# Turning half of g by DMA in a quantised feed-forward kernel, with casts, loads and scales moved between engines

### What does this kernel compute?

```python
def act_quant(x):     # per row of the last axis
    scale = 127.0 / clip(max(abs(x), axis=-1, keepdims=True), 1e-5)
    return clip(round(x * scale), -128, 127) / scale
def weight_quant(w):  # one scale for the whole matrix
    scale = 1.0 / clip(mean(abs(w)), 1e-5)
    return clip(round(w * scale), -1, 1) / scale

y = einsum('bct,bcd->bdt', x, weights[conditions])  # x 128x32x256, weights 200x32x32
h = act_quant(y) @ weight_quant(w1).T               # w1 1024x256
g = gelu(h, approximate=True)
out = x + act_quant(g) @ weight_quant(w2).T         # w2 256x1024
```

### What does the change do?

- For tiles 2 to 27, TensorE turns only the first four 128-column blocks of g, and ScalarE copies only those. GpSimd takes the constant off the other 512 columns and writes them as bf16 (g_q), and SyncE issues a DMA transposition of them straight into g_t.
- ScalarE casts y's turned integers (y_t), after the gelu of the first and third tile of a quad; before, VectorE did it. The rounding of y moves behind the copy of the turned g.
- The loads of x from quad 2 on are issued by GpSimd; stores of the middle of the run take four tiles each instead of two.
- The matrices of a quad are loaded three quads ahead instead of two, in two halves with a half-turn between them. Pair 3 is gathered directly (DIRECT 6 to 8).
- h's scale and the output's scale come from one product per pair of tiles (out_scales); y's step is taken in two instructions of one column.
- In TensorE's step the product for the next quad's pair comes ahead of down(s-4). VectorE takes a pair's scales ahead of the results of a step. The loops of SyncE, ScalarE and GpSimd are unrolled.

```diff
...
+    DIRECT = 8
     RING = 4
     TURNED = 3
+    HALVED = 2, 28
+    GROUPS = 4
+    SPLIT = 4 * P
...
+            def load_mix(quad, samples):
+                sp.wait_ge(y_ready, 2 * quad - 2)
+                for j in samples:
+                    rows = mix_dram.rearrange("(n j) c d -> j c n d", j=SPT)[j][:, QUAD * quad:QUAD * (quad + 1), :]
+                    diag = mix[quad % 2][C * j:C * j + C, :].rearrange("c (k p) -> c k p", k=QUAD)
+                    sp.dma_start(diag[:, :, C * j:C * j + C], rows).then_inc(mix_in[quad % 2], 16)
...
+            def turn_half(s, k):
+                sp.wait_ge(g_q_ready, s + 1 - HALVED[0])
+                sp.wait_ge(g_q_ready, s + 1 - HALVED[0])
+                sp.sem_inc(turn_issued, 1)
+                sp.dma_start_transpose(g_t[:, k, SPLIT:H].rearrange("p (c q) -> p c q", q=P),
+                                       g_q[:, k, :]).then_inc(g_turned_in[k], 16)
...
-            store_mix(SPT * DIRECT, 2 * QUAD * SPT).then_inc(first_stored, 16)
-            store_mix(2 * QUAD * SPT, B).then_inc(mix_stored, 16)
-            sp.wait_ge(zeros_ready, 3)
-            sp.wait_ge(first_stored, 16)
-            load_mix_pair3()
-            sp.wait_ge(x_in, 32)
-            load_x(2 * QUAD, QUAD).then_inc(x_in, 16)
+            sp.wait_ge(samples_in, 16)
+            sp.dma_start(mix_dram.rearrange("b c d -> b (c d)")[SPT * DIRECT:B, :],
+                         mix_samples[SPT * DIRECT:B, :]).then_inc(mix_stored, 16)
             sp.wait_ge(mix_stored, 16)
-            sp.wait_ge(y_ready, 2)
-            load_mix(2, 0)
-            sp.wait_ge(x_in, 48)
-            load_x(3 * QUAD, QUAD).then_inc(x_in, 16)
-            sp.wait_ge(y_ready, 4)
+            load_mix(2, range(SPT))
+            load_mix(3, range(SPT))
             turn_pair(3, 1)
-            load_mix(3, 1)
-            with sp.Fori(1, QUADS // 2 - 1) as i:
-                for parity in range(2):
-                    quad = 2 * i + parity
-                    turn_pair(2 * quad, 0)
-                    store(2 * quad - 4)
-                    sp.wait_ge(x_in, 16 * quad + 32)
-                    load_x(QUAD * (quad + 2), QUAD).then_inc(x_in, 16)
-                    turn_pair(2 * quad + 1, 1)
-                    store(2 * quad - 3)
-                    sp.wait_ge(y_ready, 2 * quad + 2)
-                    load_mix(quad + 2, parity)
-            for quad in range(QUADS - 2, QUADS):
-                for n in range(2):
-                    turn_pair(2 * quad + n, n)
-                    store(2 * quad - 4 + n)
-            for pair in range(TILES // 2 - 4, TILES // 2 - 1):
-                store(pair)
-            for tile in (TILES - 2, TILES - 1):
-                sp.wait_ge(o_free, tile + 1 + len(o_of))
-                sp.dma_start(out_rows[:, tile:tile + 1, :], x_tiles[:, tile:tile + 1, :]).then_inc(stored, 16)
-            sp.wait_ge(stored, 16 * (TILES // 2 + 1))
+            turn_half(2, 2)
+            turn_half(3, 3)
+            for quad in range(1, QUADS - 1):
+                turn_pair(2 * quad + 2, 0)
+                if quad >= 2:
+                    store(QUAD * (quad - 2), QUAD)
+                if quad + 3 < QUADS:
+                    load_mix(quad + 3, range(SPT // 2))
+                turn_half(QUAD * quad, 0)
+                if quad + 3 < QUADS:
+                    load_mix(quad + 3, range(SPT // 2, SPT))
+                turn_half(QUAD * quad + 1, 1)
+                turn_pair(2 * quad + 3, 1)
+                turn_half(QUAD * quad + 2, 2)
+                turn_half(QUAD * quad + 3, 3)
+            store(QUAD * (QUADS - 3), QUAD)
+            for first, count in ((TILES - 8, 2), (TILES - 6, 2), (TILES - 4, 2), (TILES - 2, 1), (TILES - 1, 1)):
+                store(first, count)
+            sp.wait_ge(stored, 16 * (QUADS - 2 + 5))
...
+            def load_x(quad):
+                if quad > 2:
+                    pool.wait_ge(x_in_pool, 16 * quad - 32)
+                nc.gpsimd.dma_start(x_tiles[:, QUAD * quad:QUAD * (quad + 1), :],
+                                    x_rows[:, QUAD * quad:QUAD * (quad + 1), :]).then_inc(x_in_pool, 16)
...
+            gather(range(DIRECT - 2, DIRECT))
+            load_x(2)
...
+            def whole_half(k):
+                nc.gpsimd.tensor_scalar(g_q[:, k, :], g_mag[:, k, SPLIT:H], -MAGIC, 1.0,
+                                        ALU.add, ALU.mult).then_inc(g_q_ready, 1)
+            for s in range(3):
+                pool.wait_ge(g_inv_ready, s + 1)
+                round_tile(s, s)
+                if s == 0:
+                    load_x(3)
+            pool.wait_ge(g_mag_ready, 3)
+            whole_half(2)
+            pool.wait_ge(g_inv_ready, 4)
+            round_tile(3, 3)
+            pool.wait_ge(g_mag_ready, 4)
+            whole_half(3)
+            for s in range(QUAD, TILES - QUAD):
+                k = s % RING
+                pool.wait_ge(g_inv_ready, s + 1)
+                round_tile(s, k)
+                if k == 1 and s // QUAD + 3 < QUADS:
+                    load_x(s // QUAD + 3)
+                pool.wait_ge(g_mag_ready, s + 1)
+                whole_half(k)
+            for s in range(TILES - QUAD, TILES - 1):
+                pool.wait_ge(g_inv_ready, s + 1)
+                round_tile(s, s % RING)
...
-                for c in range(HK):
+                for c in range(SPLIT // P if halved(s) else HK):
...
+                if halved(s):
+                    pe.wait_ge(g_turned_in[k], 16 * quad + 16)
...
-            def step(i, k, stage1_n=None, parity=0):
-                s = QUAD * i + k
-                up(s, k, 2 * i + k // 2)
-                down(s - 4, k)
+            def step(quad, k, stage1_n=None, parity=0):
+                s = QUAD * quad + k
+                up(s, k, quad)
                 if stage1_n is not None:
-                    mix_pair(i + 1, parity, stage1_n)
+                    mix_pair(quad + 1, stage1_n, parity)
+                down(s - 4, k, quad - 1)
...
+                for e in range(2):
+                    ins = nc.vector.tensor_scalar(y_at(p4, unit, e, 1), y_at(p4, top, e, 1), EPS, INV_QMAX,
+                                                  ALU.max, ALU.mult)
+                ins.then_inc(y_step_done, 1)
...
+            def pair_scales(pair, p4):
+                pair_max(pair, p4)
+                pair_step(pair, p4)
+                pair_inv(pair, p4)
...
+            def out_scales(p4, e=0, count=4):
+                nc.vector.tensor_tensor(y_at(p4, out_scale, e, count), y_at(p4, unit, e, count),
+                                        w_means[:, e:e + count], ALU.mult).then_inc(scales_ready, 1)
...
-            def stage1_step(i, k, pair, n):
-
-                s = QUAD * i + k
-                if not isinstance(s, int) or s >= 4:
-                    result(s - 4, k)
-                tile_max(s, k)
-                copy_pair(pair - 1, 1 - n)
-                pair_max(pair, n)
-                pair_step(pair, n)
-                tile_step(s, k)
-                pair_inv(pair, n)
-                tile_inv(s, k)
-                pair_h_scale(1 - n)
-                tile_o_scale(s, k)
+            def finished(quad, k, odd):
+                result(QUAD * (quad - 1) + k, QUAD * (1 - odd) + k, 2 * quad + 1 + k // 2)
+            def tile_scales(s, t8):
+                tile_max(s, t8)
+                tile_step(s, t8)
+                tile_inv(s, t8)
...
-                for quad in (2 * i + 1, 2 * i + 2):
-                    for n in range(2):
-                        stage1_step(quad, 2 * n, 2 * quad + 2 + n, n)
-                        step(quad, 2 * n + 1)
-
-            copy_pair(2 * QUADS - 1, 1)
-            pair_h_scale(1)
+                for odd in (1, 0):
+                    quad = 2 * i + 2 - odd
+                    for k in range(QUAD):
+                        if k % 2 == 0:
+                            pair_scales(2 * quad + 2 + k // 2, 2 * (1 - odd) + k // 2)
+                        finished(quad, k, odd)
+                        tile_scales(QUAD * quad + k, QUAD * odd + k)
+                        if k % 2 == 1:
+                            out_scales(2 * (1 - odd) + k // 2)
...
+            def cast_pair(n, landed):
+                act.wait_ge(y_turned_in[n], 16 * landed)
+                nc.scalar.activation(y_t[:, n, :], y_turned[:, n, :], ACT.Copy).then_inc(y_t_ready[n], 16)
...
-                nc.scalar.activation(g_t[:, k, :], turned[:, :], ACT.Copy, bias=-HALF_OFFSET).then_inc(g_t_ready, 1)
-
-            def step(i, k, stage1_n=None):
-                s = QUAD * i + k
-                gelu(s, k, 2 * i + k // 2)
-                if stage1_n is not None:
-                    round_pair(2 * (i + 1) + stage1_n, stage1_n)
+                columns = SPLIT if halved(s) else H
+                nc.scalar.activation(g_t[:, k, 0:columns], turned[:, 0:columns], ACT.Copy,
+                                     bias=-HALF_OFFSET).then_inc(g_t_ready, 1)
```

(147 more changed lines are left out.)

149 lines of the change are left out of this document (52 added, 97 removed).

### What does the profiler show before the change?

One profiled execution on the slowest core, in us unless ns is written; L12 is line 12 of the kernel. 1 busy time (PEld: TensorE's weight loads), 2 busy tenths in 40 slices (PEclk: granted clock), 3 DMA queues, 4 the chain that ended last, 5 costly groups with the idle time before them and its releaser, 6 DMA issues.

```text
span 106.9 us, 2653 instructions
## 1 busy us (share of the span) xinstructions
PE 95.3 (89%) x773; PEld 67.7 (63%) x773; DVE 92.6 (87%) x270; ACT 83.4 (78%) x112; POOL 46.1 (43%) x56
## 2 busy tenths in 40 slices
PE   4975685969799999999999999999999999798990
PEld 1433363646567777777777777776777776566770
DVE  5267879899699998998999999989999999599981
ACT  4026979398898988989797979797979797996710
POOL 6577706542525352625262525352535344435400
PEclk9999999999999999999999999999999999999999
DMA  0997465555713854275328343843314140403025
GB/s 11 305 300 242 161 232 172 156 140 112 227 24 76 269 61 118 52 192 174 101 51 272 88 104 77 234 128 76 94 53 108 39 122 25 135 12 107 0 98 196
DMA packets 21731, 13.75 MB, mean 129 GB/s; under 512 B 11668, under 2 KB 20980, under 8 KB 21724
## 3 DMA queue, kind: packets, MB, share of 16 engines
q1 hardware_dynamic: 21244, 13.05, 43.3%
q0 software_dynamic: 336, 0.62, 1.8%
q10 hardware_dynamic: 144, 0.00, 0.1%
HBM read 7.34 MB, written 4.62 MB: 112 GB/s over the span
## 4 chain that ended last, share of the span: by engine, by line
PE 49%; DMA 12%; DVE 9%; issue 8%; ACT 7%; POOL 7%; SPq 3%; POOLq 1%; ACTq 0%; DVEq 0%
PE h_ps L417 15%; PE gt_ps L442 8%; PE y_ps L406 8%; PE yt_ps L458 7%; PE o_ps L458 7%; POOL mix_rows L334 6%; DMA mix_samples<-in_cond_w,cond_col 5%; DMA mix<-mix_dram 3%; ACT g L798 3%; ACT g_t L807 3%; PE h_ps L458 3%; DVE g_max L593 2%; DMA y_turned<-y_int 2%; DMA mix_dram<-mix_samples 2%; PE h_ps L476 2%
## 5 line engine op out<-in xcount | busy, mean ns | idle before, releaser
L356 POOL TENSOR_SCALAR g_mag<-g,g_inv 128x1024 f32<-128x1024 f32 x31 | 34.7, 1119 | 46.5 <-DVE g_inv L611 46.5
L593 DVE TENSOR_REDUCE g_max<-g 128x1 f32<-128x1024 f32 x32 | 38.8, 1212 | 0.8 <-ACT g L798 0.7
L798 ACT ACTIVATE g<-h_ps,h_scale 128x1024 f32<-128x1024 f32 x32 | 36.0, 1125 | 0.6 <-PE h_ps L417 0.6
L417 PE MATMUL h_ps<-w_t,y_t 128*128 128x512 bf16 x128 | 32.9, 379 | 0.6 <-ACT w_t L826 0.6
L807 ACT ACTIVATE g_t<-gt_ps 128x1024 bf16<-128x1024 f16 x29 | 29.8, 1028 | 2.7 <-PE gt_ps L442 2.4
L406 PE MATMUL y_ps<-x_all,mix 128*128 (+1 forms) x64 | 17.0, 387 | 3.0 <-ACT mix L821 1.1
L442 PE MATMUL gt_ps<-ident,g_mag 128*128 128x128 f16 x240 | 18.3, 219 | 1.2 <-ACT g_t L807 0.6
L442 PEld LDWEIGHTS gt_ps<-ident,g_mag 128*128 128x128 f16 x240 | 15.7, 98 | 4.1 <-POOL g_mag L356 1.8
L417 PEld LDWEIGHTS h_ps<-w_t,y_t 128*128 128x128 bf16 x128 | 11.2, 98 | 8.5 <-ACT w_t L826 0.8
L782 ACT ACTIVATE y_int<-y_ps,y_inv 128x256 int16<-128x256 f32 x26 | 10.9, 470 | 6.0 <-DVE y_inv L575 6.0
L458 PE MATMUL yt_ps<-w_t,g_t 128*128 128x256 bf16 x112 | 14.5, 273 | 0.0
(11 more groups left out here) (79 smaller groups left out, 72.2 us busy)
## 6 DMA issues: line engine op xcount, KB each, us to landing
out<-x_all SPq DMA_DIRECT2D x15, 256.0 KB, 2.2
x_all<-in_x SPq DMA_DIRECT2D x7, 512.0 KB, 3.6
w_in<-in_w SPq DMA_DIRECT2D x2, 512.0 KB, 4.4
w_in<-in_w SPq DMA_DIRECT2D x4, 256.0 KB, 3.3
x_all<-in_x SPq DMA_DIRECT2D x2, 256.0 KB, 4.9
mix_dram<-mix_samples SPq DMA_DIRECT2D x1, 384.0 KB, 2.9
mix<-mix_dram SPq DMA_DIRECT2D x24, 16.0 KB, 1.7
out<-x_all SPq DMA_DIRECT2D x2, 128.0 KB, 1.9
```

The lines of the kernel that those rows point to most:

```text
L356: nc.gpsimd.tensor_scalar(g_mag[:, k, :], g[:, k, :], g_inv[:, k:k + 1], MAGIC, ALU.mult, ALU.add).then_inc(g_mag_ready, 1)
L417: ins = nc.tensor.matmul(h_ps[k % 2][:, n * HALF:(n + 1) * HALF], y_t[:, k // 2, (k % 2) * D + c * P:(k % 2) * D + (c + 1) * P], w1_t[:, c ...
L593: nc.vector.tensor_reduce(g_max[:, k:k + 1], g[:, k, :], AX.X, ALU.max, apply_absolute_value=True).then_inc(g_max_done, 1)
L798: nc.scalar.activation(g[:, k, :], h_ps[k % 2][:, :], ACT.Gelu_apprx_tanh, scale=h_scale[:, k:k + 1]).then_inc(g_ready, 1)
```

### What were the times without the change?

| | before |
|---|---|
| median of 3 runs (lowest to highest) | 108.71 us (108.58 to 108.84) |
| the profiled execution's own time | 108.67 us |
| its span in the profile | 106.9 us |
| busy: TensorE, its weight loads | 95.3 us (89%), 67.7 us (63%) |
| busy: VectorE, ScalarE, GpSimd | 92.6 us (87%), 83.4 us (78%), 46.1 us (43%) |
| DMA | 13.75 MB, mean 129 GB/s, hardware queue 43.3% of 16 engines' span |
| granted TensorE clock | 1.0 throughout |

### Faster or slower?

The kernel now needs 5.7% more time.

| | before | after |
|---|---|---|
| median | 108.78 us (4 runs, 108.58 to 109.54) | 115.09 us (4 runs, 114.60 to 115.58) |
| ratio of the times, 95% interval | | 1.0567 [1.0488, 1.0645] |
| the profiled execution's own time, its span | 108.67, 106.9 us | 114.60, 112.9 us |
| busy: TensorE, VectorE, ScalarE, GpSimd | 95.3, 92.6, 83.4, 46.1 us | 93.7, 92.0, 80.2, 68.4 us |
| mean granted TensorE clock | 1.00 | 0.98 |

The account below looks back on a forecast made before the run. TensorE set the pace at 5.24 us a pair; after the change VectorE would, at 4.95 to 5.05. 108.7 less 2.4 (12 pairs) less 0.3 (start) gave 106.0 us, range 103.4 to 109.8.

Parts of the forecast that it names:

- SyncE's queue fits: SyncE, per quad: six transpositions (7.2 us) plus matrices and a store take some 9.5 of 10.5 us.
- the less likely side: Whole kernel: the change makes it slower, chance 0.29, against 0.64 for faster and 0.07 for the same.
- The prediction's way to slower: SyncE's six transpositions a quad starve VectorE; a pair takes 0.2 us above 5.24, total 111.1 us; slower had chance 0.29.
- VectorE at 4.95 to 5.05 us a pair: Steady stretch: VectorE's need per pair after the change, making it the limit in place of TensorE's 5.24 us.
- this loss of interleaving: VectorE, steady stretch: small operations lose the interleaving that hid their latency; counted within the 4.95 to 5.05 us a pair.
- the term of 2.4 us: Steady stretch: with VectorE as the limit, 12 pairs gain 0.2 us each, 2.4 us in all.
- halving TensorE's turns: TensorE, 26 tiles: turning g falls from 0.45 to 0.22 us, 0.45 us a pair; TensorE alone could run at 4.8.
- 0.3 us of gain: Start: pair 3 comes by gather, freeing the SyncE queue sooner for the first loop step; perhaps 0.3 us gained.

### Why was the prediction wrong?

The prediction was 106.0 us (103.4 to 109.8), faster; measured were 115.09 us, 5.7% slower, ratio 1.0567 [1.0488, 1.0645].

**The main cause.** SyncE issues all transpositions of the kernel from one queue, each holds it for 1.19 us or more, and the change raises them from two to six a quad. In three successive quads that load matrices (38.26 to 75.21 us) the queue waited for only 0.6 to 1.5 us: its pieces and the gaps between them held it for 10.9 to 11.9 us, where a quad took 10.5 us before. y's own transpositions then stand behind half-turns of g and matrix loads, and ScalarE, which now casts their result in its in-order stream, stands still for 15.1 us in all. As the next pair is rounded only behind that cast, the delay closes into a circle: in the quad from 50.90 to 62.84 us, 2.5 us from issue to the cast, 1.95 us of ScalarE and 7.5 us of SyncE's queue make 11.94 us. With TensorE turning all blocks again, and the rest of the change kept, the kernel took 111.83 us, ratio 1.0186 [1.0101, 1.0272]: 3.8 of the 5.7 points. With the same half-turns issued into a buffer that nobody reads, it took 119.31 us, ratio 1.0899 [1.0804, 1.0994]: their presence, with GpSimd's pass that feeds them, costs 7.1 points, and the work that they save gives back 3.3 in the changed kernel (1.0899 against 1.0567).

**The step that failed first: SyncE's queue fits.** The prediction added the queue's time for a quad, 9.5 of 10.5 us, named the matrix load that waits ahead of a half-turn and ScalarE's wait for the integers, and took this for the less likely side. The sum was too small: 10.9 to 11.9 us were measured. Four matrix loads took 1.9 to 2.5 us, the store 0.6 us, single transpositions up to 1.97 us instead of 1.19, and between two pieces lie 0.04 to 0.15 us even where nothing is waited for. Each piece's place counts too: two half-turns and four matrix loads stand between the moment when y's second pair is ready and its turn. With the matrix loads of four quads left out the kernel took 111.97 us, ratio 1.0245, and with y's second transposition moved ahead of two matrix loads and a half-turn 113.52 us, ratio 1.0352: both the length of the queue and its order cost time. The prediction's way to slower was also priced too low: 0.2 us a pair over the old pace, 111.1 us. From the gelu of tile 4 to that of tile 28 it was 0.42 us a pair (68.8 against 63.8 us for 12 pairs), and 0.9 us a pair in the three quads above.

**The gain was mis-sized too: VectorE at 4.95 to 5.05 us a pair.** In the stretch without late data the changed kernel's chain of waits runs through VectorE, which waits for no other engine there and takes 5.34 and 5.16 us for two pairs, against the 5.24 us a pair that TensorE set before. Taking away the cast (0.28 us) and three scale operations did not shorten its work: seven small instructions that were interleaved took 0.98 us before, and the four of a pair's own string take 0.94 us now. The prediction named this loss of interleaving and, as far as these times show, gave it too little. So the term of 2.4 us came out as nothing in that stretch, and halving TensorE's turns (0.45 to 0.22 us a tile, as foreseen) bought nothing there: the two quads without matrix loads took 10.35 and 10.50 us, as long as before. That it would buy nothing with a free queue throughout was not run.

**The start.** 0.3 us of gain were expected from pair 3 gathered directly; the gelu of tile 4 began 0.33 us later than before.

**Not in the prediction.** A cast costs 0.63 us on ScalarE and 0.28 us on VectorE. With TensorE turning all blocks ScalarE is then full, idle for 2.0 of 50 us. Put back on VectorE while the half-turns stay, the casts give back 1.6 points (113.76 us, ratio 1.0406). In the profiled execution of that kernel no engine stood still long for y's integers, but TensorE's weight loads waited 4.8 us for late half-turns: the circle through ScalarE's cast is one way in which the full queue costs time, not the only one. With TensorE turning all blocks as well the ratio is 1.0179 beside 1.0186, so the casts are not a share that can be added to that of the half-turns.

**TensorE's stops and the clock.** Twice in the profiled execution TensorE stood still for about 2 us until a half-turn landed, and after one stop of 2.15 us it worked at a granted clock of 0.55 for 3.8 us, which cost 1.9 us more. In that execution this is part of the 6 us. It follows from late half-turns; with the half-turns issued for nobody TensorE waits for none of them, and the kernel is slower still (119.31 us, mean granted clock 0.97 in its profiled execution), so a loss of this size needs no such wait.

**Open.** With TensorE turning all blocks and the casts back on VectorE the kernel is still 1.8% above the one before [1.0%, 2.6%]. It keeps the x loads on GpSimd's queue, loads three quads ahead, stores of four tiles and VectorE's new order. Some of its transpositions landed after 2.9 to 5.0 us instead of 2.4, all in the stretch where x loads run, and three of its four executions had a mean clock of 0.984; the one at full clock took 109.62 us, 0.9% above 108.67. Crowded DMA engines thus stay a possible share of the loss in the changed kernel too: the two kernels with a shorter queue, 111.83 and 111.97 us, stayed above the 108 to 110 us that were expected if the queue were all. Which of the parts causes this was not separated.

### What carries over to other kernels?

Before work is moved to a DMA, write out the issuing queue of one period in order, with each piece's issue time, the gap behind it and the earliest moment at which its source is ready, and look for a piece that another engine's in-order stream waits for. Leave more room than one period's neat sum suggests: here 9.5 us on paper were 10.9 to 11.9 us in the trace, for a period of 10.5. Then ask how much the second-busiest engine really allows: the time of its whole string of small instructions in their new order, not the old time less the sum of what is taken off. A wait moved into the engine that produces the next input of the same queue can turn a late transfer into a loop.

### What did the hardware show?

- A DMA transposition of 128x512 two-byte elements held SyncE's queue for 1.19 us in the median (up to 1.97 us) and landed mostly after 2.4 to 2.5 us. Issued right behind a store of 512 KB it held the queue for 1.5 us and landed after 3.3 us (twice in the changed kernel); beside an x load of 512 KB by GpSimd, with the store landed and no matrix loads, after 3.4 us (once, in the kernel without those loads); beside x load, store and matrix loads after 4.8 and 5.0 us. The Trainium skill, "DMA: Bandwidth & Descriptors", section "Queues, rings and completion order", says that each DMA engine takes packets from its queues in turn; the 3.4 us beside another queue's load agree with it.
- The cast of 128x512 int16 to bf16 took 629 ns on ScalarE and 284 ns on VectorE.
- Behind one stop of 2.15 us TensorE's granted clock was down (0.55 over the next 3.8 us, 0.50 from 65 to 66 us); the stop of about 2 us that ended at 51.98 us was followed by matmuls of full speed (eight in 1.05 us, four blocks turned in 0.22 us).
